# Attention scores issued with a head of each row half in turn, and a head group's maxima scores in one piece

### What does this kernel compute?

```python
def _L0_xattn_ref(query, key, value, mask, Wq, bq, Wk, bk, Wv, bv, Wo, bo):
    ...
    q = _proj(query, Wq, bq)
    k = _proj(key, Wk, bk)
    v = _proj(value, Wv, bv)
    scores = jnp.einsum('bhqd,bhkd->bhqk', q, k) / np.sqrt(DK)
    m = mask[:, None, :, :]
    scores = jnp.where(m == 0, jnp.float32(-1000000000.0), scores)
    p = jax.nn.softmax(scores, axis=-1)
    x = jnp.einsum('bhqk,bhkd->bhqd', p, v)
    x = x.transpose(0, 2, 1, 3).reshape(query.shape[0], -1, D)
    return jnp.einsum('bsd,ed->bse', x, Wo) + bo
```

### Which lines change?

Within a group `scores_two` now goes head by head with the two halves in turn (lower, upper, lower, upper) where it did both heads of the lower half and then both of the upper. It waits once, for both banks, where it waited for each bank ahead of that bank's products. The place in group 1 where the maxima's scores and the exponentials' scores were cut in two and set between each other is gone: `scores_two` of the group comes whole, then `scores_one` whole, then `values` of group 0.

```diff
-                        def scores_two(c, k_tile, g, banks=range(2)):
-                            for b in banks:
-
-                                pe.wait_ge(z["s2_free"], c * 8 + (2 * g + b + 1))
-                                r = slice(ROWS * b, ROWS * b + ROWS)
-                                for jj in range(2):
+                        def scores_two(c, k_tile, g):
+
+                            pe.wait_ge(z["s2_free"], c * 8 + (2 * g + 2))
+                            for jj in range(2):
+                                for b in range(2):
+                                    r = slice(ROWS * b, ROWS * b + ROWS)
                                     bank = s2_bank(stage, 2 * g + b)
                                     last = nc.tensor.matmul(ps[0:KC, bank, QB * jj:QB * jj + QB],
                                                             k_tile(r, 2 * g + jj), q_all[r, 2 * g + jj, q2:q2 + QB],
                                                             start=True, stop=True)
-                                last.then_inc(z["s2_ready"], 1)
+                                    if jj == 1:
+                                        last.then_inc(z["s2_ready"], 1)
...
                             for g in range(NG):
 
-                                if one and g == 1:
-                                    scores_one(pe, c + 1, k1, g, stage, heads=(0,))
                                 if two:
-                                    scores_two(c, k2, g, range(1 if g == 1 and one else 2))
+                                    scores_two(c, k2, g)
                                     if g > 1 or g and not one:
                                         values(c, v2, g - 1)
                                 if one:
                                     if g == 0:
                                         pe.wait_ge(z[f"k_one_in{s}"], (c - s) * 8 + 16)
-                                    scores_one(pe, c + 1, k1, g, stage, heads=(1,) if g == 1 else range(2))
+                                    scores_one(pe, c + 1, k1, g, stage)
                                 if two and one and g == 1:
-                                    scores_two(c, k2, g, (1,))
                                     values(c, v2, g - 1)
```

### What does the profiler show before the change?

How to read it: one execution, slowest core, us unless ns; L and a number is a source line. 1 busy time by engine, 2 the same in 40 slices (tenths; PEclk the granted TensorE clock), 3 DMA queues, 4 the chain that set the end, 5 groups by cost and what they waited for, 6 DMA issues and landing times. The chain is left out here.

```text
span 792.5 us, 16977 instructions
## 1 busy us (share of the span) xinstructions
PE 642.6 (81%) x5334; PEld 398.9 (50%) x5334; DVE 475.1 (60%) x765; ACT 390.1 (49%) x910; POOL 280.5 (35%) x278
## 2 busy tenths in 40 slices
PE   2588872699799889968663896999998768999995
PEld 1455551344344434422222574555555747888884
DVE  5255555488578768820008686777775346666665
ACT  1234340376477656756761113665555126666663
POOL 7422234600000000000002275554444019888883
PEclk9689895699799989977997898999999869999998
DMA  4721111832123132311212000000000026555530
GB/s 117 185 79 48 48 47 52 193 90 89 38 87 114 36 92 89 89 37 51 54 54 68 0 1 0 2 0 2 1 1 1 1 75 212 174 176 179 182 136 27
DMA packets 46881, 57.96 MB, mean 73 GB/s; under 512 B 12470, under 2 KB 40667, under 8 KB 46832
## 3 DMA queue, kind: packets, MB, share of 16 engines
q1 hardware_dynamic: 45136, 54.60, 23.3%
q0 software_dynamic: 1696, 2.74, 1.6%
HBM read 51.17 MB, written 6.06 MB: 72 GB/s over the span
## 5 line engine op out<-in xcount | busy, mean ns | idle before, releaser
L274 DVE TENSOR_REDUCE mx<-ps 128x8 f32<-128x1008 f32 x160 | 189.8, 1205 | 97.1 <-PE ps L257 96.7
L944 ACT ACTIVATE probs<-ps 126x512 f32<-126x512 f32 x320 | 171.8, 596 | 112.5 <-PE ps L852 110.8
L861 PE MATMUL ps<-probs,v_two 126*9 126x256 f32 x1152 | 94.3, 401 | 12.2 <-ACT probs L944 12.2
L852 PE MATMUL ps<-q_all,k_two 64*126 64x256 bf16 x576 | 90.2, 307 | 15.7 <-DMA v_two<-v_scratch 9.1
L1648 POOL TENSOR_TENSOR scaled<-silu,c_rows 128x512 f32<-128x512 f32 x64 | 82.7, 1293 | 35.3 <-DMA c_rows<-expert_weight_scratch 17.8
L1313 POOL TENSOR_TENSOR pn<-pw,recips 128x1024 f32<-128x1024 f32 x32 | 60.6, 1892 | 64.4 <-DVE recips L1342 64.4
L1288 ACT ACTIVATE pw<-ps,neg_m 128x256 f32<-128x256 f32 x128 | 58.9, 473 | 48.5 <-DVE neg_m L1328 48.5
L852 PEld LDWEIGHTS ps<-q_all,k_two 64*126 64x126 bf16 x576 | 46.6, 139 | 66.7 <-issue 32.8
L244 POOL DMA_DIRECT2D q_all<-neg_p x12 | 6.5, 545 | 197.8 <-DVE neg_p L304 197.8
L1611 ACT ACTIVATE silu<-ps 128x512 f32<-128x512 f32 x64 | 38.2, 599 | 50.9 <-PE ps L1375 46.9
L1667 DVE TENSOR_TENSOR ps<-scaled,ps 128x512 f32<-128x512 f32 x64 | 44.6, 696 | 30.9 <-POOL scaled L1648 30.9
(11 more groups left out here) (237 smaller groups left out, 1126.8 us busy)
## 6 DMA issues: line engine op xcount, KB each, us to landing
c_rows<-expert_weight_scratch SPq DMA_DIRECT2D x32, 512.0 KB, 4.0
k_two<-k_scratch SPq DMA_DIRECT2D x36, 252.0 KB
k_one<-k_scratch SPq DMA_DIRECT2D x27, 252.0 KB, 2.6
w_raw<-in_W_up SPq DMA_DIRECT2D x32, 128.0 KB, 3.0
v_two<-v_scratch SPq DMA_DIRECT2D x36, 70.9 KB
k_scratch<-k_out SPq DMA_DIRECT2D x10, 252.0 KB
w_raw<-in_W_down SPq DMA_DIRECT2D x32, 64.0 KB, 3.1
q_scratch<-qp SPq DMA_DIRECT2D x12, 128.0 KB, 2.4
```

What stands on the lines that cost most here:

```text
L274: nc.vector.tensor_reduce(mx[:, s, :, 2 * g:2 * g + 2, :].rearrange("p a n t -> p a (n t)"), ps[:, b:b + 2, 0:4 * KC].rearrange("p b (n k) ...
L852: last = nc.tensor.matmul(ps[0:KC, bank, QB * jj:QB * jj + QB], k_tile(r, 2 * g + jj), q_all[r, 2 * g + jj, q2:q2 + QB], start=True, stop= ...
L861: last = nc.tensor.matmul(ps[32 * j:32 * j + DK + 1, AC + g // 2, QB * (g % 2):QB * (g % 2) + QB], v_tile(head_of(g, j // 2, j % 2)), prob ...
L944: nc.scalar.activation(probs[:, g % 2, 2 * b:2 * b + 2, :].rearrange("k h q -> k (h q)"), ps[0:KC, s2_bank(stage, 2 * g + b), :], ACT.Exp) ...
```

### How fast was the old version?

| | before |
|---|---|
| median of 3 runs | 794.25 us (794.18 to 797.48) |
| profiled execution, its own time | 794.36 us |
| its span in the profile | 792.5 us |
| TensorE products busy | 642.6 us (81%) |
| VectorE busy | 475.1 us (60%) |
| ScalarE busy | 390.1 us (49%) |
| the exponentials (ScalarE, L944, 320 of them) | busy 171.8 us, idle just before them 112.5 us, 110.8 us of it ended by the products of L852 |
| the maxima (VectorE, L274, 160 of them) | busy 189.8 us, idle just before them 97.1 us, 96.7 us of it ended by the products of L257 |

### What was predicted before the run?

The prediction took the loop exponential, scores, exponential to set the pace, with no engine full. It summed 794 + 26 + 1 - 1 to about 820 us, 8 times in 10 between 810 and 829 us.

### Faster or slower?

Change in run time: +3.2%.

The changed kernel takes 822.0 us (median of 4 runs, 819.5 to 823.21) where the kernel before takes 795.87 us (median of 4, 794.18 to 799.25): a ratio of 1.0319, 95% interval 1.0271 to 1.0366. Its profiled execution took 822.78 us, with a span of 821.0 us against 792.5 us.

The account below looks back on a forecast made before the run.

Parts of the forecast that it names:

- the loop exponential, scores, exponential sets the pace: Where both passes run, no engine is full; a chunk takes 5.97 or 6.21 us, with ScalarE working 4.36 us.
- each of the three later waits of a chunk becomes about 0.55 us: ScalarE's waits ahead of groups 1 to 3: 1.65 us where 0.53, 1.1 us more a chunk, 26 us over 24 chunks.
- the chunk's start keeps its wait: ScalarE's wait at a chunk's start, 1.07 or 1.31 us, stays, as the values' products and not a bank end it.
- the opening and closing chunks add 1 to 2 us: The three opening and three closing chunks, which already wait longer, add 1 to 2 us together.
- the last stage gains at most 1 us: In the last stage four banks keep ScalarE without a gap through a chunk, so it gains at most 1 us.
- halves in turn bring the second bank up to 0.2 us earlier: In scores_two, the first bank is ready no sooner; the second's 0.2 us is hidden behind ScalarE's 0.545 us of work.
- the maxima in one piece free nothing: The undivided maxima's scores in group 1 bring no gain, since VectorE will wait more, not less.
- The way to a faster end: Overlapping halves shorten TensorE's chain 0.2 us in 36 chunks' starts and last groups, waits hidden: about 787 us; faster by over 0.5%, 0.03.
- 26 + 1 - 1: The forecast's sum: 26 us from about 24 chunks, 1 from opening and closing chunks, less 1 in the last stage.

### Why was the prediction right?

The main cause of the measured outcome is the one wait for both banks. Put alone into the kernel before, with the order of the products and the divided maxima's scores of group 1 untouched, it makes 818.94 us of 796.67, ratio 1.0269 (1.0199 to 1.0339) where the whole change has 1.0319 (1.0271 to 1.0366), and the same steady rhythm as the whole change: 14.17 us for two chunks where it was 12.18. There are two banks while both softmax passes run. With a wait for each, TensorE fills one while ScalarE reads the other; with one wait for both they serve as a single buffer, and ScalarE stands still for a whole turn from its last exponential to TensorE's products and back, 0.52 us each time.

The wait is enough for the loss, but taking it alone out of the change does not undo it. With each bank's own wait put back and the halves still in turn, the kernel took 818.32 us, ratio 1.0253 (1.0193 to 1.0314), with gaps of 0.42 us: TensorE then meets the second bank's wait before it has done the first bank's second head. So the order, without the merged wait, costs most of the same loss, and the two do not add up. That order was not run in the kernel before with nothing else changed.

The steps of the prediction, one by one:

- That the loop exponential, scores, exponential sets the pace and no engine is full: held. ScalarE's exponentials take 171.8 us before and 171.7 us after; the idle time ahead of them grew by 25.2 us.
- That each of the three later waits of a chunk becomes about 0.55 us: they are 0.52 us. I took 0.1 us from the end of an exponential to the product; in the changed kernel it is 0.05 us. The 0.1 came from a misreading: I took 0.545 us, one exponential's share of a row of several, for its duration, but two in a row overlap, and one lasts 0.60 us (596 ns on average in the kernel before). The one that starts at 335.04 us there ends at about 335.64, and the product starts at 335.69. With 1.56 us of waits where 0.53 us stood a chunk takes 1.0 us more, not 1.1, and 24 chunks 23.9 us, not 26.
- That the chunk's start keeps its wait: held, 1.07 and 1.31 to 1.34 us.
- That the opening and closing chunks add 1 to 2 us: 2.3 us, what is left of the 26.2 us of the first three stages after 23.9. The sum was made with 1.
- That the last stage gains at most 1 us: it is 1.1 us shorter in the one pair of profiles, which is no more than the parts that weren't touched vary.
- That halves in turn bring the second bank up to 0.2 us earlier: this missed. With one wait for both banks they bring nothing. The changed kernel with the old order of halves has the same 0.43 us for its four products and the same 0.52 us gaps, and took 818.94 us, ratio 1.0277 (1.0231 to 1.0323). As that gain was taken to be hidden, the sum did not suffer. The prediction put the order on the side of the gains alone; that it would cost some 16 us with separate waits (1.0253 less the 1.0047 of the undivided piece) is not in it. The sum is spared that as well, since the merged wait hides it.
- That the maxima in one piece free nothing: held. The piece alone took 800.94 us, ratio 1.0047 (1.0008 to 1.0086), with 12.38 us for two chunks.
- The way to a faster end, overlap that shortens TensorE's own chain at each chunk's start: did not occur. The four products of a group took 0.43 us in the kernel before already, at 328.36 us of its trace.

So the sum was 26 + 1 - 1 and the cross-attention in fact became 25.1 us longer (26.2 - 1.1): the errors are small and partly cancel. That the two medians, 822.0 and 795.87 us, differ by just 26.1 us is in part luck, since 13 runs of the kernel before spread over 8 us. The gap of 0.52 us, always the same, three times in each chunk, is what the Trainium skill ("Perfetto Trace Analysis", Optimization Strategy) calls a consistent bubble, which can mean that SBUF or PSUM is short of room for the next tile. The trace agrees in part: ScalarE has no gap in a chunk of the last stage, which has four banks; but with the same two banks the kernel before has gaps of 0, 0.31 and 0.22 us, so here it was the merged wait that took the room.

### What carries over to other kernels?

A double buffer lives by one wait for each buffer. Before two waits are merged so that work can be reordered, look at the consumer's idle time between its reads: where two of its reads follow without a gap, as here between the first two groups of a chunk, each buffer's own wait may be what keeps them so. And an order across the buffers ties them together even if the waits stay apart, because the second buffer's wait then stands ahead of the rest of the first: separate waits gave back only 0.1 us of each 0.52 us here.

A drop in an engine's busy time is no gain by itself: TensorE's fell by 19.9 us here while the kernel lost 26.

### What did the runs show of the hardware that I had not expected?

TensorE's products on different partition halves need not be put in turn to overlap. With both banks free, four products of 256 columns take 0.43 us in either program order: in the kernel before, both heads of a half together, at 328.36 us of its trace, and in the changed kernel, halves in turn, at 341.54. The timeline of the kernel with the wait for both banks alone shows how that may come about. In group 1 of a chunk its program has two products of the exponentials' scores on the lower half, then four of the maxima's scores (lower, upper, lower, upper), then two of the exponentials' scores on the upper half:

```profile
259.66 0.32 PE L853 MATMUL ps<-q_all,k_two 64*126 64x256 bf16 x1 [0.83 <-ACT probs L945]
...
259.67 0.28 PE L257 MATMUL ps<-k_one,q_all 64*128 64x126 bf16 x2
...
259.79 0.38 PE L853 MATMUL ps<-q_all,k_two 64*126 64x256 bf16 x3
...
259.93 0.27 PE L257 MATMUL ps<-k_one,q_all 64*128 64x126 bf16 x2
```

The records start as 1, 2, 3, 2 where the program has 2, 4, 2. Of the four products for the maxima, the last in the program, an upper-half one, signals that they are ready; the packed trace keeps that signal with the record that starts at 259.74 us, and two of the other three start after it, at 259.93 and 259.98. That is what would be seen if each half took its own products in order, without regard to the other half's. The Trainium skill says of the array's tiles that they "operate independently" ("TensorEngine Tiling (Array Packing)", Key Properties), with which these records agree. It also says ("TensorE: Matmul & The Clock Gate", Step-by-step: what each phase is for) that matrix products stay in program order and only weight loads are pulled ahead; the records here start in another order, and the measurement decides for this kernel. Beyond the products that signal, the records name a product by its line and not by its half, so that the halves are what parts them is argued and not shown.

The wait of an instruction, on the other hand, held what stands behind it, for the other half too: with the halves in turn and each bank's own wait, one product went at 256.97 and the other three at 257.46, the first bank's second head among them.
